# Reordered attention windows, a pipelined norm stage and four-deep buffers in a quantised FFN

## What was changed

Three stages are edited.

- Norm: the input, its normalised copy and the statistics get three buffers; the sum and the squares of the next row tile are issued ahead of the rest of this one; the K and V weights are loaded after the norm stage, at the head of the next block.
- Attention: `p_sb` and the three small row-sum tiles have one half for even and one for odd windows, and the scores of the next window are issued ahead of the transposes of this one.
- Down projection: four buffers in place of two for weights, scales and activations; the loads of a block are issued two blocks ahead and its dequantisation one block ahead, across slice boundaries too; the reads of the residual tiles `xev` and `aev` come after the loads of the slice's first two blocks.

```diff
+            xst = [EA(nc.sbuf_tensor(f"xst{i}", [128, D], F32)) for i in range(3)]
+            xnb = [EA(nc.sbuf_tensor(f"xnb{i}", [128, D], BF16)) for i in range(3)]
...
+            a_load(0); a_load(1)
+            a_stats1(0)
+            for ti in range(12):
+                if ti + 2 < 12:
+                    a_load(ti + 2)
+                if ti + 1 < 12:
+                    a_stats1(ti + 1)
+                a_stats2(ti)
+                a_apply(ti)
+                a_trans(ti)
             pl.run(nc)
...
             pl = Plan_()
+            pl.op("gpsimd", lambda g: g.dma_start(wkv[:, 0:NG * 128], t_wkt),
+                  incs=[(s_dw, 16)])
+            pl.op("gpsimd", lambda g: g.dma_start(wkv[:, NG * 128:], t_wvt),
+                  incs=[(s_dw, 16)])
...
-                p_sb = E2c(nc.sbuf_tensor("p_sb", [128, 2048], BF16))
+                p_sb = [E2c(nc.sbuf_tensor(f"p_sb{i}", [128, 2048], BF16))
+                        for i in range(2)]
...
+                        pw = p_sb[w % 2]
+                        rcol = (w % 2) * 4 + c
...
-                              waits=[(s_sc, s_sc.v), (s_pt, pchunk_free[c])],
+                              waits=[(s_sc, s_sc.v),
+                                     (s_pt, pchunk_free[(w % 2, c)])],
...
                     win_scores(h, 0)
                     if h + 1 < NH:
                         q_proj(h + 1, 0)
+                    win_scores(h, 1)
                     win_transposes(h, 0)
-                    win_scores(h, 1)
                     if h + 1 < NH:
                         q_proj(h + 1, 1)
+                    win_scores(h, 2)
                     win_transposes(h, 1)
-                    win_scores(h, 2)
                     win_transposes(h, 2)
                     av_block(h, 0)
                     if h + 1 < NH:
                         q_rot_rope(h + 1)
                     win_scores(h, 3)
+                    win_scores(h, 4)
                     win_transposes(h, 3)
-                    win_scores(h, 4)
                     win_transposes(h, 4)
                     av_block(h, 1)
...
+            NBUF = 4
...
+            def f_loads(m):
+                hs, ic0, nm = MACROS[m]
+                par = m % NBUF
+                free = consumed(m - NBUF)
...
+                      waits=[(s_fpe, free)], incs=[(s_fdw[par], 16)])
...
+                      waits=[(s_fpe, free)], incs=[(s_fylp[par], 16)])
...
+                      waits=[(s_fdq, m - NBUF + 1)], incs=[(s_fdb[par], 16)])
...
+            f_loads(0)
+            f_loads(1)
+            f_deq(0)
+            for m in range(NMAC):
+                hs, ic0, nm = MACROS[m]
+                if ic0 == 0:
+                    f_xaev(hs)
+                if m + 2 < NMAC:
+                    f_loads(m + 2)
+                if m + 1 < NMAC:
+                    f_deq(m + 1)
+                f_mms(m)
+                if ic0 + nm == NIC:
+                    f_evacs(hs)
```

More of the change, by code:

```diff
@@ L196, in build_nc @@
             xnth = E1(nc.sbuf_tensor("xnth", [128, NG * 512], BF16))
[L197 to L201, removed]
+            stA = contextlib.ExitStack()
+            EA = stA.enter_context
+            xst = [EA(nc.sbuf_tensor(f"xst{i}", [128, D], F32)) for i in range(3)]
+            xnb = [EA(nc.sbuf_tensor(f"xnb{i}", [128, D], BF16)) for i in range(3)]
+            mk1 = lambda n: [EA(nc.sbuf_tensor(f"{n}{i}", [128, 1], F32))
+                             for i in range(3)]
             st1v, stnm, stss, stvr, stsd, strs = (mk1("st1v"), mk1("stnm"),
@@ L204, in build_nc @@
                                                   mk1("stsd"), mk1("strs"))
[L205 to L210, removed]
+            s_dga = [Sem(st1, nc, f"s_dga{i}") for i in range(3)]
             s_nm = Sem(st1, nc, "s_nm")
@@ L226, in build_nc, with a_load, a_stats1 @@
             pl = Plan_()
[L227 to L233, removed]
+            def a_load(ti):
+                p = ti % 3
                 pl.op("gpsimd",
                       lambda sy, p=p, ti=ti: sy.dma_start(xst[p][:, :], t_xs[ti]),
-                      waits=([(s_sq, ti - 1), (s_xn, ti - 1)] if ti >= 2 else []),
+                      waits=([(s_sq, ti - 2), (s_xn, ti - 2)] if ti >= 3 else []),
                       incs=[(s_dga[p], 16)])
+            def a_stats1(ti):
+                p = ti % 3
+                scr = xnb[ti % 3]
                 def a_red(v, p=p):
@@ L242, in a_red, with a_stats2 @@
                                                -1.0 / D)
-                pl.op("vector", a_red, waits=[(s_dga[p], 16 * (ti // 2 + 1))],
-                      incs=[(s_nm, 1)])
+                pl.op("vector", a_red,
+                      waits=[(s_dga[p], 16 * (ti // 3 + 1)),
+                             (s_sq, ti - 2)],
+                      incs=[(s_nm, 1)], fence=True)
                 pl.op("scalar",
[L247 to L252, removed]
+                      lambda s, p=p, scr=scr: s.activation(
+                          scr[:, :], xst[p][:, :],
+                          AF.Square, bias=stnm[p][:, :], scale=1.0,
+                          accum_out=stss[p][:, :]),
+                      waits=[(s_nm, s_nm.v), (s_var, ti - 3),
+                             (s_xtp, 4 * (ti - 2))],
+                      incs=[(s_sq, 1)], fence=True)
+            def a_stats2(ti):
+                p = ti % 3
                 pl.op("vector",
-                      lambda v, p=p: v.tensor_scalar(stvr[p][:, :], stss[p][:, :],
+                      lambda v, p=p: v.tensor_scalar(stvr[p][:, :],
+                                                     stss[p][:, :],
                                                      1.0 / D, EPS, ALU.mult,
                                                      ALU.add),
-                      waits=[(s_sq, s_sq.v)], incs=[(s_var, 1)])
+                      waits=[(s_sq, ti + 1)], incs=[(s_var, 1)])
                 pl.op("scalar",
@@ L260, in build_nc, with a_apply @@
                                                   AF.Sqrt),
-                      waits=[(s_var, s_var.v), (s_xn, ti - 1)], incs=[(s_sd, 1)])
+                      waits=[(s_var, s_var.v), (s_xn, ti - 3)],
+                      incs=[(s_sd, 1)], fence=True)
+            def a_apply(ti):
+                p = ti % 3
                 def a_xn(v, p=p):
@@ L268, in build_nc, with a_trans @@
                 pl.op("vector", a_xn,
-                      waits=[(s_sd, s_sd.v), (s_xtp, 4 * (ti - 1))],
+                      waits=[(s_sd, ti + 1), (s_xtp, 4 * (ti - 1))],
                       incs=[(s_xn, 1)], fence=True)
+            def a_trans(ti):
+                p = ti % 3
                 dstt, span, coff = xn_dest(ti)
@@ L284, in build_nc @@
                     pl.op("tensor", a_tp,
-                          waits=[(s_xn, s_xn.v), (s_xv, fidx - 1)],
+                          waits=[(s_xn, ti + 1), (s_xv, fidx - 1)],
                           incs=[(s_xtp, 1)])
@@ L296, in build_nc @@
                           incs=[(s_xv, 1)])
-            pl.run(nc)
+            a_load(0); a_load(1)
[8 more added lines that the diff above has]
+                a_trans(ti)
+            pl.run(nc)
+            stA.close()
+            wkv = E1(nc.sbuf_tensor("wkv", [128, 2 * NG * 128], BF16))
+            ktv = E1(nc.sbuf_tensor("ktv", [128, THALO], BF16))
+            rtmp1 = E1(nc.sbuf_tensor("rtmp1", [128, 512], F32))
+            rtmp2 = E1(nc.sbuf_tensor("rtmp2", [128, 512], F32))
             s_kpe = Sem(st1, nc, "s_kpe")
@@ L330, in bk_mm @@
                         return ins
-                    waits = [(s_dw, 32)] if (which == 0 and b == 0) else []
+                    waits = [(s_dw, s_dw.v)] if (which == 0 and b == 0) else []
                     if which == 1:
@@ L413, in build_nc @@
                 qtmp2 = E2c(nc.sbuf_tensor("qtmp2", [128, 512], F32))
-                rs_sb = E2c(nc.sbuf_tensor("rs_sb", [128, 4], F32))
-                rc_sb = E2c(nc.sbuf_tensor("rc_sb", [128, 4], F32))
-                sv_sb = E2c(nc.sbuf_tensor("sv_sb", [128, 4], F32))
+                rs_sb = E2c(nc.sbuf_tensor("rs_sb", [128, 8], F32))
+                rc_sb = E2c(nc.sbuf_tensor("rc_sb", [128, 8], F32))
+                sv_sb = E2c(nc.sbuf_tensor("sv_sb", [128, 8], F32))
                 s_wqd = [Sem(st2c, nc, f"s_wqd{i}") for i in range(2)]
@@ L442, in build_nc @@
                 pt_i = 0
-                pchunk_free = {c: 0 for c in range(4)}
+                pchunk_free = {(s, c): 0 for s in range(2)
+                               for c in range(4)}
                 slot_free = {0: 0, 1: 0, 2: 0}
@@ L556, in c_pp @@
                                 chain(v, v.tensor_mul(
-                                    p_sb[:, sl], p_sb[:, sl], sb_w4m[:, :]))
+                                    pw[:, sl], pw[:, sl], sb_w4m[:, :]))
                                 chain(v, v.reduce_sum(
-                                    rs_sb[:, c:c + 1], p_sb[:, sl], AX.X))
```

(142 more changed lines are left out.)

8 lines of the change are left out of this document (4 added, 4 removed).

## The computation

```python
xn = _layernorm(x)                       # x: 1 x 8192 x 4096
Q = (xn @ Wq.T).reshape(B, S, 32, 128).transpose(0, 2, 1, 3)
K = xn @ Wk.T;  V = xn @ Wv.T            # one head each
Qr = Q * cos + _rotate_half(Q) * sin
Kr = K * cos + _rotate_half(K) * sin
# for each window of 512 positions, every 256:
attn = sigmoid(Qw @ Kw.T * SCALE);  attn = attn / sum(attn, axis=-1)
# the halves in which windows overlap are blended with linear weights
attn_out = blended(attn @ Vw) @ Wo.T
Wg, Wu, Wd = [(q - 8) * repeat(s, 128, axis=0) for gate, up, down]
ffn = (silu(xn @ Wg) * (xn @ Wu)) @ Wd   # 4096 -> 11008 -> 4096
y = x + attn_out + ffn
```

## Where the time went without the edit

| | before |
|---|---|
| time, median of 2 runs | 7,255.75 us (7,169.79 to 7,341.7) |
| time of the profiled execution | 7,198.56 us |
| its span on the slowest core | 7,197.0 us (all cores 7,089.1 to 7,197.0) |
| PE busy | 5,510.7 us, 77% |
| DVE busy | 2,157.6 us, 30% |
| ACT busy | 790.9 us, 11% |

### Its profile

How to read it: one execution, slowest core, us unless ns; L and a number is a source line. 1 busy time by engine, 2 the same in 40 slices (tenths; PEclk the granted TensorE clock), 3 DMA queues, 4 the chain that set the end, 5 groups by cost and what they waited for, 6 DMA issues and landing times. The chain is left out here.

```text
span 7197.0 us, 74180 instructions; the slowest of 8 cores (7089.1 to 7197.0 us)
## 1 busy us (share of the span) xinstructions
PE 5510.7 (77%) x26831; PEld 2679.9 (37%) x26831; DVE 2157.6 (30%) x4615; ACT 790.9 (11%) x2635; POOL 456.2 (6%) x781
## 2 busy tenths in 40 slices
PE   1677777666679899999999999996665755755756
PEld 1433333333368744444444444442222222222322
DVE  3233333334411133333333333331212222222122
ACT  3233333333300000000000000000000000000000
POOL 0000000000000000000000000000101111111100
PEclk7666666677789999999999999998887877877878
DMA  5101100101044366666666666765666676766666
GB/s 169 47 18 19 23 18 18 24 18 24 7 93 105 89 168 158 165 159 164 160 163 161 163 162 162 162 161 146 191 186 171 181 187 174 191 172 192 178 179 169
DMA packets 315613, 917.59 MB, mean 127 GB/s; under 512 B 20224, under 2 KB 124800, under 8 KB 262912
## 3 DMA queue, kind: packets, MB, share of 16 engines
q0 software_dynamic: 183056, 673.27, 40.2%
q1 hardware_dynamic: 132208, 239.59, 10.2%
HBM read 1194.31 MB, written 58.21 MB: 174 GB/s over the span
## 5 line engine op out<-in xcount | busy, mean ns | idle before, releaser
L959 PE MATMUL pb<-dqb,ytl 128*128 128x512 bf16 x5504 | 1375.9, 417 | 890.9 <-DVE fb_v L71 890.9
L818 PE MATMUL pb<-xnt,gq 128*128 128x512 bf16 x5504 | 1203.8, 380 | 26.4 <-DVE fb_v L71 26.4
L959 PEld LDWEIGHTS pb<-dqb,ytl 128*128 128x128 bf16 x5504 | 572.8, 105 | 1694.0 <-issue 1167.2
L818 PE MATMUL pb<-xnt,uq 128*128 128x512 bf16 x5504 | 1202.0, 379 | 0.0
L946 DVE SCALAR_TENSOR_TENSOR dqb<-dqb,db 128x2048 bf16<-128x2048 int16 (+1 forms) x176 | 394.9, 2244 | 1698.6 <-DMA db<-dss 1698.6
L795 DVE SCALAR_TENSOR_TENSOR gq<-gq,gb 128x4096 bf16<-128x4096 int16 x86 | 380.6, 4425 | 1487.3 <-DMA gb<-gss 1487.3
L818 PEld LDWEIGHTS pb<-xnt,gq 128*128 128x128 bf16 x5504 | 538.1, 98 | 678.0 <-issue 29.1
L818 PEld LDWEIGHTS pb<-xnt,uq 128*128 128x128 bf16 x5504 | 538.5, 98 | 649.4
L473 PE MATMUL pb<-xnt,wq 128*128 128x512 bf16 x2048 | 530.1, 425 | 10.7 <-DMA wq<-wqt 10.7
L583 PE MATMUL pb<-sb_id,p_sb 128*128 128x128 bf16 x2048 | 246.8, 271 | 342.0 <-DVE fb_v L71 285.5
L710 PE MATMUL pb<-wo,at_sb 128*128 128x256 bf16 x4096 | 456.9, 275 | 50.7 <-DVE fb_v L71 32.9
(11 more groups left out here) (70 smaller groups left out, 2157.7 us busy)
## 6 DMA issues: line engine op xcount, KB each, us to landing
ytl<-ytb SPq DMA_DIRECT2D x168, 1024.0 KB, 7.2
gq<-gqt POOLq DMA_DIRECT2D x86, 1024.0 KB, 8.3
uq<-uqt POOLq DMA_DIRECT2D x86, 1024.0 KB, 14.3
gb<-gss POOLq DMA_DIRECT2D x86, 1024.0 KB, 16.7
ub<-uss POOLq DMA_DIRECT2D x86, 1024.0 KB, 19.5
dqb<-dqt POOLq DMA_DIRECT2D x168, 512.0 KB, 9.2
db<-dss POOLq DMA_DIRECT2D x168, 512.0 KB, 9.9
wq<-wqt POOLq DMA_DIRECT2D x32, 1024.0 KB, 7.8
```

The lines of the kernel that those rows point to most:

```text
L818: ins = t.matmul(pbank[bki][:, :], src[:, j * 128:(j + 1) * 128].bitcast(BF16), xnt[:, j * TOWN + ts * 512: j * TOWN + ts * 512 + 512], st ...
L959: ins = t.matmul(pbank[tc][:, :], ytl[par][:, ici * TOWN + tc * 128: ici * TOWN + (tc + 1) * 128], dqb[par][:, ici * 512:(ici + 1) * 512] ...
```

## On the chip

New time over old: 0.9233, so faster.

| | before | after |
|---|---|---|
| time, median of all runs | 7,158.15 us (10 runs, from 7,110.47) | 6,672.88 us (11 runs, from 6,572.44) |
| ratio after to before | | 0.9233, 95% interval 0.9192 to 0.9273 |
| profiled execution: its time, span of the slowest core | 7,198.56 us, 7,197.0 us | 6,958.57 us, 6,957.0 us |

The account below looks back on a forecast made before the run. The prediction took DMA transfers to bound the down projection, the larger part, once four buffers removed their pauses. From 7,198 us it took 530, 205 (attention) and 15 (norm), giving about 6,450 us, range 6,150 to 6,720.

Parts of the forecast that it names:

- The first term: Down projection: four buffers take away the transfer pauses, so the stage falls from about 2,267 to 1,740 us, saving about 530.
- the other 220 us: Attention and norm: 205 us counted for attention's hidden waits and clock, 15 us net for the norm stage.
- a floor of 1,570 us: Down projection: 88 block pairs at 16.9 us of full DMA need about 1,490 us; residual reads add some 10 per slice.
- The 170 us on top: Down projection: estimate added to the floor for residual reads that wait for the previous slice's evacuation and hold later loads.
- The way named to end slower: All cores' transfers slow one another, the down stage keeps its length, score bursts lengthen attention: about 7,350 us; slower, chance 0.02.
- Attention, forecast about 205 us with the clock's share: Attention: 205 us for hiding part of the transposes' waits and for a granted clock that fewer gaps may raise.
- The step that failed: Attention: issuing the next window's scores first hides perhaps half of the 342 us that transposes wait.
- The clock in attention, forecast to rise from 0.68: Attention: granted clock 0.68, PE busy for 905 of 1,280 us; fewer gaps may raise it, counted within the 205 us.
- The norm, forecast 15 us: Norm stage: more overlap, but K and V weights now load after it, exposed; 15 us gained net.

## Looking back

### Why the prediction was right in the sum of one stage and wrong in another

**The whole.** From 7,198 us the forecast took 530 off the down projection, 205 off attention and 15 off the norm, which gave 6,450 us in a range of 6,150 to 6,720. The median measured was 6,672.88 us, 6,572.44 at best. The first term came; the other 220 us did not, and the time still falls into the range because the range was wide enough to lose them.

**The main cause.** The kernel is faster because the down projection's tiles have four buffers in place of two. Four buffers alone, in the old order of issue, take that stage from 2,237 to 1,763 us; two buffers in the new order leave it at 2,142 to 2,218 us. With two buffers the DMA engines carried nothing for 5 us of the 24 that a pair of blocks took where it was read closely, because both buffers were held. Over the stage the trace of core 4 before has 117 such pauses of 1 us or more, 5.3 us long in the median and 630 us in all; core 3 after has 28, 58 us in all. With four buffers the engines are busy for 0.94 of the stage, so that its bytes now set most of its length. With only the down projection put back, the kernel took 0.9992 of its old time (0.9955 to 1.0028).

The Trainium skill's page "Trainium Kernel Development and Optimization", section Best Practices, advises double-buffering so that transfers and compute overlap. Here the trace shows that two buffers overlap them only in part: a DMA share of 0.67 with two, 0.94 with four.

**The down projection, forecast 530 us, measured 527.** The step from the bursts' DMA shares to a floor of 1,570 us and from there to 1,740 held; the stage took 1,710. Its inside was a little different, and that the sum fell within 30 us of the stage was in part luck. Share times length gives 0.94 x 1,710 = 1,607 us of DMA work after and 0.67 x 2,236 = 1,498 before: the same bytes (405 and 407 MB by the rates of the two views) cost 7% more once the transfers hardly pause. The floor of 1,570 lies between the two. The 170 us on top, for the residual reads that wait at each slice boundary, were an estimate that no row gave; 140 us of them were used up, 37 by the costlier transfers and 103 by time beyond the transfers. The wait itself is there: at a boundary the matmuls still stand still for about 42 us, 45 before. The way named to end slower, in which the transfers slow one another until the stage keeps its length, did not come: they cost 7% more and the stage lost 527 us. Whether the 7% comes from the other cores was not tried.

**Attention, forecast about 205 us with the clock's share, measured 3.** The step that failed is that the next window's scores, issued first, hide half of what the transposes wait for. They waited 342 us before and 288 after. What the profile calls a wait for VectorE's fence, the small write that follows each of its operations, is the end of a queue and not one operation. Each transposition needs a PSUM bank, of which there are two, and its bank comes free when VectorE or ScalarE has copied the transposition two before it. Issuing window 4's scores ahead of window 3's transposes also put window 4's scalings ahead of window 3's copies in VectorE's order. PE's timeline on core 3 after shows the price, four transposes of window 3 and then those of window 4:

```profile
1006.26 1.28 PE L617 MATMUL pb<-sb_id,p_sb 128*128 128x128 bf16 x8 [1.72 <-DVE fb_v L71]
1007.77 0.58 PE L617 MATMUL pb<-sb_id,p_sb 128*128 128x128 bf16 x4 [0.23 <-ACT fb_s L73]
1013.07 1.01 PE L617 MATMUL pb<-sb_id,p_sb 128*128 128x128 bf16 x8 [4.71 <-DVE fb_v L71]
1014.34 0.58 PE L617 MATMUL pb<-sb_id,p_sb 128*128 128x128 bf16 x4 [0.26 <-DVE fb_v L71]
```

and VectorE's timeline over that wait, with its masked scalings (L590 and L592) and the copy (L639) that ends it:

```profile
1007.97 0.35 DVE L599 TENSOR_SCALAR p_sb<-p_sb,sv_sb 128x512 bf16<-128x512 bf16 x1
1008.25 0.42 DVE L590 TENSOR_TENSOR p_sb<-p_sb,sb_w4m 128x512 bf16<-128x512 bf16 x1
...
1008.77 0.69 DVE L592 TENSOR_REDUCE rs_sb<-p_sb 128x1 f32<-128x512 bf16 x1
...
1010.09 0.35 DVE L599 TENSOR_SCALAR p_sb<-p_sb,sv_sb 128x512 bf16<-128x512 bf16 x1
1010.37 0.42 DVE L590 TENSOR_TENSOR p_sb<-p_sb,sb_w4m 128x512 bf16<-128x512 bf16 x1
...
1010.89 0.69 DVE L592 TENSOR_REDUCE rs_sb<-p_sb 128x1 f32<-128x512 bf16 x1
...
1012.22 0.35 DVE L599 TENSOR_SCALAR p_sb<-p_sb,sv_sb 128x512 bf16<-128x512 bf16 x1
1012.49 0.42 DVE L639 COPY pt<-pb 128x512 bf16<-128x512 bf16 x1
```

The transposes that the copy at 1012.49 takes out had ended by 1007.54. The copy comes after two masked scalings, 4.2 us of them, and PE, which needs that bank for the fourth transposition of window 3, stands for 4.71 us. The same wait is there in 31 heads, 4.74 us in the mean. The part of a head from the rotary matmuls to the next head's first scores went from 20.8 to 19.7 us in the mean; the other part, in which the Q projections had already hidden the first windows' waits, went from 30.4 to 31.5 us, so that a head gained nothing. Over the stage, 54 us less idle ahead of the transposes were paid with 33 us more ahead of the scores and 16 us more PE busy time.

The Trainium skill's page "PSUM — Partial Sum Buffer", section Engine vs sequencer instructions, says that the queues of ScalarE and VectorE are strict first-in, first-out. The trace agrees: the copy at 1012.49 went last although its input was there some 5 us earlier.

Moving the copies ahead of the scalings gave back 51 to 57 us (from 1,659 to between 1,602 and 1,608), so the queue's order is one part. The other is VectorE's own work in that stretch: from the rotary products at 1000.81 to the copy at 1012.49 it hardly pauses, though over the stage it is busy for 657 of 1,659 us. Without the mask's product and row sum the stage took 1,548 to 1,553 us, at least 106 less. How the two share the wait is open: a shorter scaling also lets the copy behind it go sooner, so this run bears on both.

**The clock in attention, forecast to rise from 0.68, did not.** That figure was read on core 2, where a Q matmul took 436 ns (median) and attention 1,729 us; from that core came the base of 7,198 us too. On cores where a Q matmul took 379 ns and attention some 1,660 us, the clock of the stage was 0.74 before and 0.73 after. It rose only where the waits did fall: to 0.77 with the copies moved ahead of the scalings, and to 0.77 without the mask.

**The norm, forecast 15 us, measured nothing.** The overlap works: the last transposes begin at 208.3 us in place of 223.5. But the K and V weights, formerly loaded at 41 us, are now issued at 210.4 and 210.9 us, and the first K matmul starts at 225.1 us, 225.4 before. The 15 us that the overlap gains at its end are what the exposed load costs: the matmuls wait 16.5 us for it. The forecast gave only the net, so which of its two sides was off can't be told from it. That reading is from the traces; it was not tried alone.

### What to carry to other kernels

Read the depth of buffers from the DMA share inside one period: if transfers stop because every buffer is held, depth paid here until the share neared 1 (0.67 to 0.94), and the bytes then gave most of the new time. Before an engine's work is moved earlier to hide a wait, write down the order that the other engines' queues get from it: here one step issued scores, sigmoids and scalings together, so moving it ahead on TensorE moved it ahead on VectorE too. A wait for an engine that is idle for most of a stage can still be that engine's own work, packed into one stretch.

### What the runs showed of the hardware that was not expected

A gap costs more than its length. In the down projection, 416 us less idle brought 122 us less matmul time at the same count (mean 420 to 394 ns), with the granted clock going from 0.80 to 0.88. In the kernel before the clock was 0.50, the lower of its two levels (1.2 of 2.4 GHz), over 27 us without a matmul and 1.00 over 5 us of matmuls without a pause; a block of 32 matmuls took 9.16 us behind a gap of 5.02 us and, in the kernel after, 7.07 us behind one of 0.48 us. Without the mask, 79 us less idle ahead of the transposes came with 27 us less busy time in attention and a clock of 0.77 in place of 0.73.

The same transfers took 1,498 us of full DMA time (0.67 of 2,236) with pauses and 1,607 us (0.94 of 1,710) nearly without. Why is open.
